# Rope angles in a transfer of their own, and a new order of side work, in an eight-core MoE and attention kernel

**Profile.** How to read it: one execution, slowest core, us unless ns; L and a number is a source line. 1 busy time by engine, 2 the same in 40 slices (tenths; PEclk the granted TensorE clock), 3 DMA queues, 4 the chain that set the end, 5 groups by cost and what they waited for, 6 DMA issues and landing times.

```text
span 157.9 us, 2579 instructions; the slowest of 8 cores (156.3 to 157.9 us)
## 1 busy us (share of the span) xinstructions
PE 145.5 (92%) x876; PEld 132.0 (84%) x876; DVE 103.6 (66%) x367; ACT 99.3 (63%) x191; POOL 15.9 (10%) x32
## 2 busy tenths in 40 slices
PE   7769999960999999999999999999999999999991
PEld 7568878950989999999988988899999999999980
DVE  0898689992608468678147986997489855535341
ACT  3379999806858878670003899810358688787830
POOL 1000039987000000000000000000000000000000
PEclk9999999998579999999999999999999999999999
DMA  5999920000000000000000000000000000000000
GB/s 131 234 295 307 343 101 0 0 0 0 0 0 4 0 0 2 0 4 0 0 0 0 4 0 2 0 0 4 0 0 0 6 0 2 0 0 4 0 33 33
DMA packets 2317, 5.97 MB, mean 38 GB/s; under 512 B 256, under 2 KB 1152, under 8 KB 2304
## 3 DMA queue, kind: packets, MB, share of 16 engines
q1 hardware_dynamic: 2016, 5.54, 11.5%
q10 hardware_dynamic: 288, 0.26, 0.5%
HBM read 5.54 MB, written 0.26 MB: 37 GB/s over the span
## 4 chain that ended last, share of the span: by engine, by line
PE 68%; DMA 9%; POOL 8%; ACT 4%; SPq 4%; issue 3%; DVE 1%
PE banks L398 32%; DMA attn_b<-attn_in 9%; PE banks L367 7%; PE banks L368 7%; PE banks L369 7%; POOL th L798 4%; PE banks L748 4%; SPq L851 4%; PE banks L713 3%; ACT r L376 3%; PE banks L693 2%; PE banks L615 1%; POOL attn_b L807 1%; ACT L815 1%; PE banks L721 1%
## 5 line engine op out<-in xcount | busy, mean ns | idle before, releaser
L398 PE MATMUL banks<-r,down_raw 128*128 128x256 f32 x272 | 70.9, 386 | 0.4 <-DVE r L387 0.4
L387 DVE TENSOR_TENSOR r<-r,root 128x512 f32<-128x512 f32 x64 | 43.1, 689 | 29.8 <-ACT r L380 20.9
L376 ACT ACTIVATE r<-banks 128x512 f32<-128x512 f32 x68 | 41.0, 604 | 22.4 <-PE banks L369 21.4
L398 PEld LDWEIGHTS banks<-r,down_raw 128*128 128x128 f32 x272 | 48.5, 194 | 5.2 <-DVE r L387 0.8
L380 ACT ACTIVATE r<-r 128x512 f32<-128x512 f32 x68 | 43.5, 641 | 1.3
L367 PE MATMUL banks<-xT_hi,up_hi 128*128 128x256 f32 x102 | 37.5, 368 | 5.4 <-ACT r L376 5.4
L368 PE MATMUL banks<-xT_lo,up_hi 128*128 128x256 f32 x102 | 29.3, 287 | 0.0
L369 PE MATMUL banks<-xT_hi,up_lo 128*128 128x256 f32 x102 | 29.2, 287 | 0.0
L367 PEld LDWEIGHTS banks<-xT_hi,up_hi 128*128 128x128 f32 x102 | 19.8, 194 | 7.3 <-ACT r L376 6.0
L368 PEld LDWEIGHTS banks<-xT_lo,up_hi 128*128 128x128 f32 x102 | 19.9, 195 | 1.1
L369 PEld LDWEIGHTS banks<-xT_hi,up_lo 128*128 128x128 f32 x102 | 19.9, 195 | 0.0
(11 more groups left out here) (136 smaller groups left out, 139.3 us busy)
## 6 DMA issues: line engine op xcount, KB each, us to landing
up_raw<-up_w SPq DMA_DIRECT2D x4, 512.0 KB, 8.8
down_raw<-down_w SPq DMA_DIRECT2D x4, 512.0 KB, 12.7
attn_b<-attn_in SPq DMA_DIRECT2D x1, 673.5 KB, 14.9
out<-x SPq DMA_DIRECT2D x2, 128.0 KB, 2.0
router_b<-router_in ACTq DMA_DIRECT2D x1, 128.0 KB, 3.1
x<-x SPq DMA_DIRECT2D x1, 128.0 KB, 2.9
x<-x ACTq DMA_DIRECT2D x1, 128.0 KB, 4.1
up_raw<-up_w SPq DMA_DIRECT2D x1, 128.0 KB, 3.7
```

Source lines behind the costliest of these rows:

```text
L376: nc.scalar.activation(r[:, n % NR], H[n % NH], ACT.Relu).then_inc(S["relu"], 1)
L387: nc.vector.tensor_tensor(r[:, n % NR], r[:, n % NR], weights, ALU.mult).then_inc(S["weighted"], 1)
L398: i = nc.tensor.matmul(ACC, down_raw[:, c], r[:, n % NR, k], start=c == 0, stop=c == NC - 1)
```

**Starting point.**

- time of the profiled execution: 159.74 us
- span of its slowest core: 157.9 us
- TensorE matmul busy: 145.5 us (92%)
- VectorE busy: 103.6 us (66%)
- ScalarE busy: 99.3 us (63%)
- GpSimd busy: 15.9 us (10%)
- mean granted TensorE clock of this core: 0.978
- attention bundle: 673.5 KB, 14.9 us from issue to landing

**Reference program.**

```python
x = x + 0.5 * ffn(layernorm(x), ...)
x = x + attn(layernorm(x) * ln_w + ln_b, ...)
x = x + 0.5 * ffn(layernorm(x), ...)

# ffn: routing over 64 experts (8 of them, from 4 groups of 8), each 128 -> 64 -> 128
scores = sigmoid(xf @ router_w.T)
...                                    # top 8 of the best 4 groups, normalised, times 2.5
out = sum_e combine[:, e] * (square(relu(xf @ up_w[e])) @ down_w[e])
out += square(relu(xf @ shared_up_w)) @ shared_down_w

# attn: 16 heads of 8, weights 1 + s + s*s/2 instead of exp(s)
freqs = theta / 220.0 * freqs_base            # 4 frequencies
ang = arange(256)[:, None] * freqs
q, k = rope(q, cos(ang), sin(ang)), rope(k, cos(ang), sin(ang))
```

**Change tried.** The rope angles and theta (49 of 1347 columns of the attention bundle) become a transfer of their own, issued from ScalarE's queue behind the router bundle, and GpSimd waits for that one. The sines stand ahead of place 28 and no longer 30 of ScalarE's order. The transposed tables use the PSUM bank of `SIDE[2]` in place of `SIDE[0]`; the waits that guard the bank move with it. The pieces of weights have other borders, and the tables of order are new, most of all up to about place 64; on ScalarE three of the high copies, the second sigmoid and the first root move up.

```diff
-PIECES = [(0, 2), (2, 10), (10, 18), (18, 26), (26, 34)]
+PIECES = [(0, 2), (2, 6), (6, 14), (14, 24), (24, 34)]
...
 DOWNS_BEFORE = (
-    0, 0, 0, 0, 0, 0, 0, 1, 1, 1, 1, 1, 2, 3, 4, 5, 6, 7, 8, 9, 10, 11, 13, 14, 15, 16, 17, 18, 19,
-    20, 21, 23, 24, 25, 34, 34, 34, 34, 34, 35, 35, 35, 35, 35, 36, 40, 43, 44, 45, 46, 47, 49, 50,
+    0, 0, 0, 0, 0, 0, 0, 1, 1, 1, 1, 1, 1, 2, 3, 4, 5, 6, 7, 8, 10, 11, 12, 13, 14, 15, 17, 18, 19,
+    20, 22, 23, 24, 27, 34, 34, 34, 34, 34, 34, 35, 35, 35, 35, 36, 40, 43, 44, 45, 46, 47, 49, 50,
     51, 51, 52, 53, 54, 55, 56, 57, 58, 59, 60, 61, 62, 63, 64,
 )
 SQUARES_BEFORE = (
-    0, 1, 2, 2, 3, 4, 5, 6, 7, 8, 9, 10, 11, 12, 12, 13, 14, 15, 16, 17, 18, 19, 22, 23, 24, 25, 26,
+    0, 1, 1, 1, 2, 3, 4, 5, 5, 5, 6, 7, 8, 9, 10, 11, 12, 13, 14, 16, 17, 18, 20, 22, 23, 25, 26,
     27, 28, 29, 30, 31, 32, 33, 34, 35, 36, 37, 38, 39, 40, 41, 42, 43, 44, 45, 46, 47, 48, 49, 50,
     51, 52, 53, 54, 55, 56, 57, 58, 59, 60, 61, 62, 63, 64, 65, 66, 67,
 )
 PE_SIDE = {
-    0: "xT:0 router:0", 1: "shared:0", 2: "xT:1", 4: "router:1", 9: "shared:1", 11: "ccT:0", 34: "ccT:1",
-    44: "tables:0", 46: "out:0", 53: "hT:0", 55: "kv:0 q:0", 59: "state:0.0 shift:0 state:0.1", 60: "sums:0 outp:0",
-    62: "atT:0", 63: "y:0", 65: "xT:2", 66: "router:2", 67: "shared:2", 69: "out:1", 78: "hT:1",
-    79: "ccT:2 q:1 kv:1", 80: "shift:1", 82: "state:1.0", 83: "state:1.1 sums:1", 84: "outp:1", 87: "atT:1",
+    0: "xT:0 router:0", 1: "shared:0", 3: "xT:1", 5: "router:1", 10: "shared:1", 12: "ccT:0", 29: "ccT:1",
+    42: "tables:0", 44: "out:0", 51: "hT:0", 53: "kv:0 q:0", 57: "shift:0 state:0.0", 58: "state:0.1 sums:0",
+    59: "outp:0", 62: "atT:0", 63: "y:0", 65: "xT:2", 66: "router:2", 67: "shared:2", 69: "out:1", 78: "hT:1",
+    79: "ccT:2 q:1 kv:1", 81: "shift:1", 82: "state:1.0", 83: "state:1.1 sums:1", 84: "outp:1", 87: "atT:1",
...
 ACT_SIDE = {
-    0: "xT:0 sig:0", 1: "shared:0", 2: "high:0", 3: "xT:1", 5: "high:1", 14: "shared:1", 18: "root:0", 23: "sig:1",
-    25: "high:2", 26: "high:3", 28: "high:4", 30: "sines:0", 42: "root:1", 52: "acc:0", 53: "tables:0", 62: "hT:0",
-    64: "v:0 keys:0", 67: "sq:0", 68: "sums:0 atT:0 xT:2 sig:2 shared:2 acc:1", 82: "hT:1", 83: "root:2",
+    0: "xT:0 sig:0", 1: "shared:0", 3: "high:0", 4: "xT:1", 5: "high:1", 12: "high:2", 13: "high:3 shared:1",
+    14: "sig:1 root:0", 26: "high:4", 28: "sines:0", 34: "root:1", 52: "tables:0 acc:0", 60: "hT:0",
+    62: "v:0 keys:0", 64: "sq:0", 66: "sums:0", 68: "atT:0 xT:2 sig:2 shared:2 acc:1", 82: "hT:1", 83: "root:2",
...
 DVE_SIDE = {
     0: "norm:0 scale:0.0 scale:0.1 split:0 norm:1 route:0.0",
-    1: "route:0.1 split:1 route:0.2 scale:1.0 route:0.3 scale:1.1 route:0.4 low:0 route:0.5 low:1", 6: "route:1.0",
-    7: "low:2", 8: "low:3", 9: "low:4", 10: "route:1.1", 11: "route:1.2", 12: "route:1.3", 13: "route:1.4",
-    14: "route:1.5", 27: "xo:0 anorm:0.0", 28: "anorm:0.1", 29: "anorm:0.2", 31: "k:0", 32: "kf:0 q:0",
-    33: "state:0.0",
-    34: "qf:0.0 qf:0.1 state:0.1 at:0 x2:0 norm:2 scale:2.0 scale:2.1 split:2 route:2.0 route:2.1 xo:1 route:2.2",
-    35: "anorm:1.0 route:2.3 anorm:1.1 route:2.4 anorm:1.2 route:2.5", 36: "q:1 k:1", 37: "kf:1 qf:1.0",
-    38: "qf:1.1", 39: "state:1.0", 41: "state:1.1", 45: "at:1", 46: "x2:1 norm:3 scale:3.0 scale:3.1",
-    47: "split:3", 48: "route:3.0", 49: "route:3.1", 50: "route:3.2", 51: "route:3.3 route:3.4 route:3.5",
-    67: "xo:2", 68: "xo:3",
+    1: "route:0.1 split:1 route:0.2 scale:1.0 route:0.3 scale:1.1 route:0.4 low:0 route:0.5 low:1 low:2",
+    2: "low:3", 3: "route:1.0", 4: "route:1.1", 5: "route:1.2", 6: "low:4", 7: "route:1.3", 8: "route:1.4",
+    9: "route:1.5", 26: "xo:0 anorm:0.0", 27: "anorm:0.1", 28: "anorm:0.2", 30: "k:0", 31: "q:0 kf:0",
+    33: "qf:0.0 qf:0.1 state:0.0 state:0.1 at:0",
+    34: "x2:0 norm:2 scale:2.0 scale:2.1 split:2 route:2.0 route:2.1 xo:1 route:2.2 anorm:1.0",
+    35: "route:2.3 anorm:1.1 route:2.4 anorm:1.2 route:2.5", 36: "q:1 k:1", 37: "kf:1", 38: "qf:1.0",
+    39: "qf:1.1 state:1.0", 41: "state:1.1", 45: "at:1", 46: "x2:1 norm:3 scale:3.0 scale:3.1", 47: "split:3",
+    48: "route:3.0", 49: "route:3.1", 50: "route:3.2", 51: "route:3.3 route:3.4 route:3.5", 67: "xo:2", 68: "xo:3",
...
-ATTN_IN = (2 * D, 2 * D, D, (ND - 1) * P, VW, 1, 1, KT, KT, KT, 1)
+ATTN_IN = (2 * D, 2 * D, D, (ND - 1) * P, VW, 1, 1)
+ANGLES_IN = (KT, KT, KT, 1)
...
-        wq, wkv, wo, shift, mask, lnw, lnb, pos, base, sign, theta = cut(attn_b, ATTN_IN)
+        wq, wkv, wo, shift, mask, lnw, lnb = cut(attn_b, ATTN_IN)
+        angles_b = sb("angles_b", [P, sum(ANGLES_IN)])
+        pos, base, sign, theta = cut(angles_b, ANGLES_IN)
...
-        TAB = SIDE[0].rearrange("p (w t) -> p w t", w=2)
+        TAB = SIDE[2].rearrange("p (w t) -> p w t", w=2)
...
         def pe_transpose_out(pe, q):
             pe.wait_ge(S["acc"], q + 1)
 
-            if q == 0:
-                pe.wait_ge(tables_ready, 1)
...
         def pe_a_kv(pe, u):
             pe.wait_ge(A["hT"], u + 1)
             if u == 0:
+                pe.wait_ge(tables_ready, 1)
                 pe.wait_ge(S["root"], CB)
...
         def pool_angles(pool, own):
             ve = nc.gpsimd
             q, rest, product = th[:, 1:2], th[:, 2:3], th[:, 4:5]
-            pool.wait_ge(load_of["attn"], 16)
+            pool.wait_ge(load_of["angles"], 16)
...
         def pe_tables(pe):
             pe.wait_ge(wide_ready, 1)
-            pe.wait_ge(S["xT_hi"], 1)
+            pe.wait_ge(S["root"], 1)
             for w in range(2):
                 for s in range(BS):
                     i = nc.tensor.transpose(TAB[:, w, s * P:(s + 1) * P], wide[:, w, s], ident)
...
         @block.scalar
         def _(act):
             act.dma_start(router_b[:], router_in).then_inc(load_of["early"], 16)
+            act.dma_start(angles_b[:], angles_in).then_inc(load_of["angles"], 16)
             act.dma_start(x0[:, 1], x[:, 1]).then_inc(load_of["x1"], 16)
...
+        "angles_in": join(angles, np.tile(given["theta"].reshape(1, 1), (P, 1))),
         "attn_in": join(given["w_q"], given["w_q"][:, swap], w_k, w_v, given["w_o"], shift, mask,
-                        column(given["ln_w"]), column(given["ln_b"]), angles, np.tile(given["theta"].reshape(1, 1), (P, 1))),
+                        column(given["ln_w"]), column(given["ln_b"])),
```

More of the change, by code:

```diff
@@ L187, in cut, with build @@
     return [bundle[:, int(b - n):int(b)] for b, n in zip(ends, widths)]
-def build(nc, x, router_in, attn_in, up_w, down_w, out):
+def build(nc, x, router_in, angles_in, attn_in, up_w, down_w, out):
     with ExitStack() as ctx:
@@ L272, in build @@
         load_of = {n: sem(f"load_{n}") for n in
-                   ["x0", "x1", "early", "attn"]
+                   ["x0", "x1", "early", "angles", "attn"]
                    + [f"up{k}" for k in range(len(PIECES))] + [f"down{k}" for k in range(len(PIECES))]}
```

**After the run.** Change in run time: -5.1%.

The kernel after takes 151.74 us (median of 4 runs, 151.53 to 151.87) against 159.66 us for the kernel before: a ratio of 0.949, with a 95% interval of 0.944 to 0.954, or 7.9 us less.

The account below looks back on a forecast made before the run. The prediction took the kernel to be bound by one late chain, from the attention bundle's late landing through GpSimd's angles to the sines; 159.6 - 5.25 - 2.9 - 0.9 + 0.6 = 151.2 us, predicted as 151.1 us, range 149.5 to 153.3 us.

Parts of the forecast that it names:

- two small terms: Early in the kernel: 0.9 us gained by the smaller second weight piece, 0.6 us charged for ScalarE's early high copies, root and sigmoid.
- The step that TensorE can bridge a gap of 3.4 us in ScalarE's relus: At the sines and two table loads: TensorE bridged 4.2 us of the old gap, so it should not stop; 5.25 us back.
- 2.9 us had been summed: Half-clock stretches right behind the stall, back only by 46 us: 0.3, 1.0, 1.0 and 0.56 us regained, 2.9 us.
- The 0.9 us for the smaller second piece: At 9.10 us: 256 instead of 512 KB at some 300 GB/s lands 0.9 us sooner and cuts a 1.32 us wait.
- The 0.6 us charged for ScalarE's early cluster of work: ScalarE's places 12 to 14: about 3.7 us of work while TensorE has only ups to run; 0.6 us charged.
- its 15 us: GpSimd's chain on the angles, 15 us before, would end near 20 us, or near 27 us if slowed by half.
- feared that it would get longer in a busier neighbourhood: GpSimd beside busy VectorE needs twice its time, early cluster stops TensorE: new stall and half-clock, near 161 us; slower, chance 0.02.

**Why the prediction was right, and which terms were off.**

The forecast was 151.1 us in a range of 149.5 to 153.3 us; measured were 151.74 us. Its account of the cause stands, its two small terms do not.

**The main cause is the late start of the rope angles, which stopped TensorE and then halved its clock.** In the kernel before the angles came at the end of a 673.5 KB transfer that landed at 22.2 us. GpSimd needed until 37 us, ScalarE waited 5.93 us at the sines, and with no relus TensorE stood still for 5.25 us (4.3 to 5.6 us by core). With the angles in their own early transfer and nothing else altered the kernel took 153.6 us in place of 159.5 us, and TensorE's stall was gone on all cores. With everything else of the change but GpSimd's early start on them it took 155.7 to 156.5 us, and the stall was back with 2.3 to 2.6 us.

**The stall cost its length, 5.25 us.** Between the kernel before with spare matmuls in the stall (157.0 us, no half-rate clock) and the kernel after lie 5.3 us. The step that TensorE can bridge a gap of 3.4 us in ScalarE's relus, in which the sines and two table loads stand, as it had bridged 4.2 us of the old gap of 9.5 us, held: the gap is 3.6 us after, and TensorE waits 0.2 us at most behind it on the slowest core.

**The half-rate clock was a cost of its own, 2.5 us where 2.9 us had been summed.** Granted were 0.57, 0.50, 0.50 and 0.72 in the four stretches of 2 us from 38 us on; TensorE ran again from 39.38 us. With 18 spare matmuls in the stall, and the angles as late as before, the clock stayed at 1.00 and the time fell from 159.5 to 157.0 us (1.9 to 2.9 us less by the interval, so the difference from the sum is within it). So the clock fell because TensorE stood still. The Trainium skill, in "TensorE: Matmul & The Clock Gate", Part 1, says that the clock follows how busy TensorE has been and takes two levels, 1.2 and 2.4 GHz; the trace agrees, with 0.50 in the two stretches between the edges and 1.00 behind them.

**The 0.9 us for the smaller second piece of the up-projection's weights (256 KB in place of 512 KB) were mis-sized; against the kernel before they are hardly to be had.** No run changed the pieces alone in that kernel, so this rests on the profiles. The wait of 1.32 us that the term rested on was that of the slowest core (157.9 us), but cores 0, 1 and 4 followed it at 157.3 to 157.7 us and did not wait for the piece at all. Without the wait core 4 would have been the slowest, 0.2 us below. In every profile here one to three cores start with matmuls of double length: in the kernel before, these same cores 0, 1 and 4, whose next up-projections began at 9.39 to 9.73 us. After, these are cores 3 and 7, at 9.59 and 9.42 us, and they are the slowest two, 150.1 and 149.7 us against 148.4 to 148.8 us for the rest, of which three still waited 0.56 to 0.72 us for the smaller piece. The timeline of the slowest core (core 3) of the kernel after:

```profile
7.35 2.02 PE L365 MATMUL banks<-xTf,up_raw 128*128 128x256 f32 x4
...
9.59 2.39 PE L365 MATMUL banks<-xTf,up_raw 128*128 128x256 f32 x8
```

The same two rows of core 2, which took 148.6 us:

```profile
6.79 1.08 PE L365 MATMUL banks<-xTf,up_raw 128*128 128x256 f32 x4
...
7.92 1.89 PE L365 MATMUL banks<-xTf,up_raw 128*128 128x256 f32 x8
```

What the pieces do is something else: they keep the early transfer's gain. With it, but with the old pieces and orders, three cores waited 1.9 to 2.5 us for the second piece and ran on at the half-rate clock (153.6 us); with the new pieces they did not (151.3 us), a gain of 2.3 us. In the new orders the old pieces cost 1.0 us (152.7 us). With the early transfer and the old pieces 7 of 10 executions had a core with a mean clock of 0.986 to 0.989, with the new pieces 1 of 8. The second piece came at 8.5 to 9.2 us on the waiting cores of the kernel before, at 9.4 us at the latest in two further kernels without the early transfer, and as late as 9.9 and 10.15 us in the two with the angles' transfer and the old pieces; that the small transfer delays it is likely, but rests on one profile each and was not isolated.

**The 0.6 us charged for ScalarE's early cluster of work were too much.** Two high copies, a sigmoid and a root now stand together on ScalarE, from 17.6 to 21.8 us on the slowest core. TensorE's idle time from 16 to 24 us is 0.34 us on the two slowest cores after and 0.10 to 0.25 us on the others, and it had been 0.36 to 0.39 us on seven of the eight cores before. The new orders with the moved sines and bank are worth nothing by themselves once the angles are early: without them, 151.3 us (0.954, 0.948 to 0.959), with them, 151.7 us (0.949, 0.944 to 0.954).

With the terms as measured the sum closes: 159.6 less 5.25 less 2.5 is 151.9 us, and 151.7 us were measured. The two wrong terms, 0.9 down and 0.6 up, nearly cancelled; that the forecast came within 0.6 us is in part luck.

**Not foreseen: two fifths of GpSimd's late chain was VectorE's doing.** The prediction took its 15 us as given and feared that it would get longer in a busier neighbourhood. It became 7.0 us: at its late place one operation of GpSimd had waited 5.9 us beside an unbroken row of VectorE operations, as the last part tells. So on the slowest core the angles were ready at 12.6 us and not near 20 us, though GpSimd could start on them only at 4.6 to 5.9 us, by core, and not by about 4 us.

**What to carry to other kernels.**

Look for small inputs packed at the end of a large bundle whose first reader runs a long chain of small operations: their landing time, not their size, is what counts, and a transfer of 24.5 KB bought 5.9 us here. Count a TensorE stall at its length plus what the half-rate stretch behind it costs, where one follows: 5.25 and 2.5 us here. After moving a transfer forward look at what now arrives later on every core, since the slowest core sets the time and one core's wait is not the kernel's.

**What the runs showed of the hardware.**

- **Back-to-back VectorE operations with two SBUF inputs shut GpSimd out for their whole row.** In the kernel before one GpSimd operation per core, on one column or at most 16, took 6.04 to 6.20 us beside seven such VectorE operations without a gap; beside one-input MAX8 operations just before them, also without a gap, GpSimd's operations on the slowest core took 0.19 to 0.22 us. With routing operations put between them, and the angles as late as before, the long operation vanished on all cores, GpSimd's longest operation on the angles was about 1.9 us, its chain on the slowest core took 12.0 us in place of 14.7 with single VectorE operations of 1.2 us still holding it up, and the kernel took 156.7 us against 159.3 us. The Trainium skill, in the "GPSIMD Engine Reference", section 8, says that GpSimd shares its SBUF interfaces with VectorE and contends with instructions that have two SBUF inputs; the trace agrees, and in it the wait is as long as the unbroken row.
- **A wait of TensorE does not always bring the half-rate clock.** After waits of 1.9, 2.1 and 2.5 us for the second piece in one kernel the granted clock fell to 0.50; after one of 2.4 us in another it stayed at 1.00. With the low parts spread out, cores with a stall of 2.4 to 3.1 us had mean clocks of 0.978 to 0.988, and one with 2.5 us had 0.997, with 1.00 throughout from 30 to 50 us. After waits of 0.3 to 1.7 us for that piece it did not fall.
- **The granted clock's column did not show the slow start.** On core 3 of the kernel after, the first four up-projection records, at 7 to 9 us, took 2.02 us where core 2 took 1.08 us, and the column gave 1.00 for both.
